# Multiplying zeros on TensorE where it would wait, in an eight-layer kernel

## What was changed

A tile of 128x512 bf16 zeros is filled at the start, and `keep_busy` multiplies it by itself n times into a PSUM bank that nothing reads at that time. Calls of it are put into TensorE's list ahead of waits. Nothing that the kernel computes is changed, and no other engine's list but one fill on GpSimd.

```diff
+        self.blank = sb("blank", [P, BANK], BF16)
...
+    def keep_busy(self, pe, bank, n):
+        for _ in range(n):
+            pe.matmul(bank, self.blank[:, 0:P], self.blank[:], start=True, stop=True)
...
 load_stream:
+            pool.memset(core.blank[:], 0.0).then_inc(filled, 1)
...
+        def _(pe):
+            pe.wait_ge(filled, 1)
+            core.keep_busy(pe, core.psum[:, 0:BANK], 14)
 boundary:
+                core.keep_busy(pe, idle, 6)
+                for n in range(n_pow):
+                    pe.wait_ge(pow_in, n + 1)
+                    core.keep_busy(pe, idle, 6 if n < n_pow - 1 else 4)
                 for n in range(nt):
                     pe.wait_ge(source_ready, n + 1)
...
+                core.keep_busy(pe, idle, 3)
 causal_attention:
                 last.then_inc(low_ready, 1)
+                core.keep_busy(pe, ps[:, TB + 1, :], 3)
                 pe.wait_ge(low_sb, 1)
...
+            core.keep_busy(pe, ps[:, TB + 1, :], 8)
             pe.wait_ge(k_padded, 1)
             turn(k_pad, range(KCH), TPB, 0, ktr_ready)
+            core.keep_busy(pe, ps[:, TB + 1, :], 9)
             pe.wait_ge(q_padded, 1)
...
+            core.keep_busy(pe, ps[:, YB, :], 3)
             pe.wait_ge(kT_sb, 1)
...
                 if h + 2 < NH:
                     score(h + 2)
+                core.keep_busy(pe, ps[:, YB, :], 2)
                 pe.wait_ge(probs_ready, h + 1)
 shared_attention (ahead of its waits, in order): 2, 4, 3, 4, 2
 selective_lora (the same): 12, 16, 2, 5, 2, 2
 Tables.pe_sums (delta prologue):
+        self.core.keep_busy(pe, self.before_g, 36)
         pe.wait_ge(self.g_ready, 1)
...
+        self.core.keep_busy(pe, self.before_g, 10)
         pe.wait_ge(self.parts_ready, 1)
 delta_heads:
         tables.pe_inputs(pe)
+        core.keep_busy(pe, T[:, 0], 12)
         pe.wait_ge(s["x_hi"], 1)
...
         def a_transpose(g, m):
+            if g == 0:
+                core.keep_busy(pe, L[:, 0], 4 if m else 24)
             pe.wait_ge(s["act_ready"], 2 * g + m + 1)
 (a_back and a_gate: 4 each where g == 0)
```

More of the change, by code:

```diff
@@ L154, in _ @@
         def _(pool):
+            pool.memset(core.blank[:], 0.0).then_inc(filled, 1)
             pool.memset(core.minus_half[:], -0.5).then_inc(filled, 1)
-            pool.wait_ge(filled, 1)
+            pool.wait_ge(filled, 2)
+        @block.tensor
+        def _(pe):
+            pe.wait_ge(filled, 1)
+            core.keep_busy(pe, core.psum[:, 0:BANK], 14)
 def boundary(core, tag, close=True, open_=True, rms=None, loads=()):
@@ L168, in boundary @@
         tr = st.ps([P, nt, BANK])
+        idle = st.ps([P, BANK])
         chain_s, pow_in, pow_out, source_ready, tr_ready, weight_in = st.sems(
@@ L982, in shared_attention @@
         qkp, vp, ptp, op_, otp, yp = bank(R), bank(), bank(), bank(), bank(), bank()
+        idle = yp[:].rearrange("p t d -> p (t d)")
         sp_ = st.ps([P, TPB, BANK])[:, :, 0:S]
@@ L1004, in _ @@
             last.then_inc(v_ready, 1)
+            core.keep_busy(pe, idle, 2)
             pe.wait_ge(qk_sb, 1)
@@ L1008, in _ @@
                           stop=True).then_inc(scores_ready, 1)
+            core.keep_busy(pe, idle, 4)
             for t in range(TPB):
@@ L1113, in selective_lora @@
         tile = lambda n: slice(n * P, (n + 1) * P)
+        idle = outp[:].rearrange("p n d -> p (n d)")
         block = st.block()
@@ L1132, in _ @@
             last.then_inc(shift_ready, 1)
+            core.keep_busy(pe, idle, 12)
             pe.wait_ge(shift_sb, 1)
@@ L1138, in _ @@
             last.then_inc(proj_ready, 1)
+            core.keep_busy(pe, idle, 16)
             pe.wait_ge(onehot_ready, 1)
@@ L1146, in _ @@
             last.then_inc(deb_ready, 1)
+            core.keep_busy(pe, idle, 5)
             pe.wait_ge(xd_ready, 1)
@@ L1282, in banks @@
         self.cTp = T[0:SPLIT, 0, 0:S]
+        self.before_g = T[:, 0]
     def pe_inputs(self, pe):
@@ L1512, in a_back @@
         def a_back(g):
+            if g == 0:
+                core.keep_busy(pe, L[:, 0], 4)
             at("unit_ready", g)
```

## The program it belongs to

```python
x = L0_attn_x                                   # (4, 256, 256)
x = x + LN(causal_attention_rope(LN(x)))        # 16 heads of 16, 4 key heads, low-rank q and kv
x = x + LN(moe16(LN(x)))                        # 16 experts, top 2 by softmax, and a shared expert
x = x + LN(gated_delta_net(LN(x)))              # 32 heads, short convolutions, a scan over time, a dense FFN
x = x + LN(selective_lora(LN(x)))
x = x + LN(single_head_attention(LN(x)))
x = x + LN(moe8(LN(x)))                         # 8 experts, top 2 by sigmoid, and shared experts
x = x + LN(causal_attention_bias(LN(x)))        # 16 heads of 16, biases, RMS norm first
x = x + LN(moe16(LN(x)))
```

## Where the time went without the edit

| what | before |
|---|---|
| median of 3 runs | 924.52 us (920.86 to 928.48) |
| the profiled execution's own time | 926.98 us |
| its span, slowest core (core 4) | 925.1 us |
| spans of the 8 cores | 909.7 to 925.1 us |
| mean granted TensorE clock of the cores | 0.824 to 0.873 |
| TensorE busy (PE) | 758.9 us, 82% |
| VectorE busy (DVE) | 549.2 us, 59% |
| ScalarE busy (ACT) | 373.5 us, 40% |
| GpSimd busy (POOL) | 117.6 us, 13% |

### Its profile

How to read it: one execution, slowest core, us unless ns; L and a number is a source line. 1 busy time by engine, 2 the same in 40 slices (tenths; PEclk the granted TensorE clock), 3 DMA queues, 4 the chain that set the end, 5 groups by cost and what they waited for, 6 DMA issues and landing times. The chain is left out here.

```text
span 925.1 us, 17745 instructions; the slowest of 8 cores (909.7 to 925.1 us)
## 1 busy us (share of the span) xinstructions
PE 758.9 (82%) x7146; PEld 671.8 (73%) x7154; DVE 549.2 (59%) x1249; ACT 373.5 (40%) x844; POOL 117.6 (13%) x99
## 2 busy tenths in 40 slices
PE   3996999338999999999999995644679999499397
PEld 2784898237898898989898984632379999368196
DVE  3433798785576767675868442464278888544134
ACT  1331665224546354545544431430157666112032
POOL 1000000523224040422222000000000000200000
PEclk9555899558799999999999977665779999655599
DMA  1001573300101102010100000310056664100573
GB/s 43 1 1 41 162 164 75 96 30 23 54 2 54 53 20 70 9 63 19 54 18 2 19 2 18 102 57 26 3 165 195 189 177 132 49 1 0 158 195 93
DMA packets 54410, 60.88 MB, mean 66 GB/s; under 512 B 8389, under 2 KB 43834, under 8 KB 54202
## 3 DMA queue, kind: packets, MB, share of 16 engines
q1 hardware_dynamic: 54330, 59.75, 22.4%
HBM read 59.61 MB, written 0.13 MB: 65 GB/s over the span
## 5 line engine op out<-in xcount | busy, mean ns | idle before, releaser
L1766 ACT COPY dh_Z<-psum 128x256 f32<-128x256 f32 x96 | 35.1, 373 | 116.1 <-PE psum L1557 113.6
L1909 DVE SCALAR_TENSOR_TENSOR dh_conv<-psum,dh_w,dh_conv 128x255 f32<-128x255 f32 (+2 forms) x144 | 60.1, 473 | 27.2 <-ACT dh_conv L1728 26.6
L258 POOL TENSOR_TENSOR b_rstd<-b_ve,minus_half 128x2 f32<-128x2 f32 (+1 forms) x18 | 12.5, 697 | 480.1 <-DVE b_ve L208 478.3
L459 PE MATMUL psum<-m_x_h,m_w_h 128*128 128x256 f32 x308 | 64.7, 292 | 0.6 <-DVE m_w_l L544 0.6
L459 PE MATMUL psum<-m_x_l,m_w_h 128*128 128x256 f32 x308 | 63.6, 289 | 0.0
L459 PE MATMUL psum<-m_x_h,m_w_l 128*128 128x256 f32 x308 | 63.2, 287 | 0.0
L528 ACT ACTIVATE m_silu<-psum 128x256 f32<-128x256 f32 (+1 forms) x104 | 36.9, 355 | 57.7 <-PE psum L459 57.5
L1967 DVE COPY_PREDICATED dh_ZT<-dh_masks,psum 128x256 f32<-128x256 int32 x96 | 43.3, 490 | 25.7 <-PE psum L1591 24.2
L1557 PE MATMUL psum<-ident,dh_ZT 128*128 128x128 f32 x384 | 53.7, 286 | 3.6 <-DVE dh_ZT L1967 3.4
L1581 PEld LDWEIGHTS psum<-dh_Z,dh_AT 64*64 64x64 f32 (+1 forms) x1408 | 46.4, 133 | 10.5 <-ACT dh_Z L1766 8.0
L1591 PE MATMUL psum<-dh_ZT,dh_X 64*64 64x32 f32 (+2 forms) x1408 | 51.9, 218 | 1.2 <-ACT dh_X L1774 1.1
(11 more groups left out here) (404 smaller groups left out, 1885.4 us busy)
## 6 DMA issues: line engine op xcount, KB each, us to landing
m_w<-in_ffn SPq DMA_DIRECT2D x50, 384.0 KB, 3.2
m_w_all<-in_ffn SPq DMA_DIRECT2D x50, 256.0 KB, 4.5
dh_w<-in_w_head SPq DMA_DIRECT2D x8, 780.0 KB, 4.3
m_w_down<-in_ffn SPq DMA_DIRECT2D x38, 128.0 KB, 4.2
dh_w_gate<-in_w_gatehead SPq DMA_DIRECT2D x8, 384.0 KB, 4.9
dh_w_out<-in_w_ohead SPq DMA_DIRECT2D x8, 384.0 KB, 3.1
df_w<-in_ffn SPq DMA_DIRECT2D x6, 384.0 KB, 7.2
m_w_down<-in_ffn SPq DMA_DIRECT2D x32, 64.0 KB, 3.3
```

The source lines that it names most:

```text
L258: pool.tensor_tensor(rstd[:], ve[:], core.minus_half[:, 0:nt], ALU.pow).then_inc(pow_out, 1)
L459: last = pe.matmul(gu[:, j % GUS, g, :], a[:, g * KC + k], b[:, k, :], start=n == 0 and k == 0, stop=n == len(products) - 1 and k == KC - 1)
L1766: act.copy(packed(Z[:, q * GH:(q + 1) * GH, :], m), pairs(L[:, q, :].rearrange("p (n c) -> p n c", n=GH), m, 0)).then_inc(s["z_ready"], 1)
L1909: last = dve.scalar_tensor_tensor(out, src, tap_of(m, c, TAPS - 1 - back), out, ALU.mult, ALU.add)
```

## A guess before measuring

Both head loops were taken as bound by TensorE at half its clock. Savings in loops, bias projections and other low-clock pieces summed to 57 us, less 6 and 8 us: 43 us, so 881 us, range 860 to 908 us.

## Measured

The edit saved 3.5% of the run time.

The kernel takes 892.65 us (median of 4 runs, 889.23 to 903.86) against 924.02 us before (4 runs): a ratio of 0.9646, 95% interval 0.9616 to 0.9676, which is 33 us at 924 us. Medians in this document are over all executions of a kernel, ratios over the undisturbed ones alone. The forecast was 881 us. The profiled execution of after took 889.23 us; its cores span 874.6 to 887.1 us (909.7 to 925.1 before), at a mean granted clock of 0.936 to 0.954 (0.824 to 0.873 before).

A forecast was written before the change was run, and what follows sets the result against it.

The forecast's parts named there:

- That the fills lift the clock and the real products then run faster: TensorE's low-clock stretches: zeros fill the waits, real products may run at full clock, and TensorE's own path there halves.
- The rival: Head loops: clock stays at 0.50, 64 zero products cost 28 us against 5 won elsewhere; about 947 us, chance of slower 0.06.
- The loops: Rope and bias head loops: heads fall from 2.96 to about 1.92 and 2.0 to 1.45 us, saving 16-17 and 8-9 us.
- The bias projections: Projections of the bias attention, 14.59 busy us at a granted clock of 0.50, were to give about 7 us.
- The small pieces: Other low-clock stretches, such as attention ends, delta prologue, selective layer and first expert chunks: an estimated 25 us in all.

## Afterwards

### Why the prediction was right in kind and too large

The main cause of the gain is the clock at which TensorE runs its own bound stretches: on the core that was read, the two head loops and the bias projections went from a granted 0.50 (1.2 GHz) to 1.00 (2.4 GHz). A rope head fell from 2.97 to 2.04 us and a bias head from 2.01 to 1.54, and the two head attentions give 27.6 of the 34.8 us by which the stages differ. That it is the zeros in the loop that hold the clock was shown by taking them out alone: on every core it then fell back inside the loops and stayed down, and the kernel took 904.65 us instead of 892.65. That they cannot do it alone was shown by leaving only them in: 941.57 us, no gain over before, and in the traced execution two of eight cores per loop ran at the half rate, zeros included. With the zeros of the two head attentions alone, inside the loops and ahead of them, both loops ran at the full clock on all eight cores (905.25 us); with all the other zeros alone neither loop kept it (907.86 us). The Trainium skill, "TensorE: Matmul & The Clock Gate", section "What's actually happening", calls the low clock the default state, which activity releases; the trace agrees in part: the loops stand at 1.00 once the zeros are in them, but before the change TensorE was busy for 24.00 of 24 us in the rope loop and stood at 0.50 all the same.

**That the fills lift the clock and the real products then run faster: right.** The rival, a clock that stays at 0.50 under the zeros and about 947 us, is what happened with the loops' zeros alone, on two of the eight cores per loop; with the fills ahead of the loop it happened on none.

**The loops, 16 to 17 and 8 to 9 us: too large; this is the step that failed by most.** Measured as the median of eight cores they gave 12.7 and 5.6 us, 18.3 instead of about 25. Two sizes were off. First, a head does not halve: with the loops' zeros taken out it took 1.65 us at the full clock, not 1.48, and 1.15 in the bias loop, not 1.00. From start to start the six 16-column products went from 1.13 to 0.59 us, but the transposes only from 0.70 to 0.39, the scores from 0.72 to 0.42 and the mask from 0.41 to 0.25. With the zeros, forecast at 0.44 us a pair and measured at 0.44, a head came to 2.04 and not 1.92. Second, the forecast read the slowest core and took the whole loop to be at the half clock. Four of the eight cores had run the first rope heads at 1.65 us before the change already; their rope loop was 43.3 to 43.6 us long and not 47.9, so that they had less to win. The bias loop was entered at the full rate on all eight, with 0.52 to 0.54 us a score, and heads of 2.01 us followed within the first six. On the core that the forecast read, the loops gave 14.8 and 6.7 us.

**The bias projections, about 7 us: right, 6.7.** It could have been 9.3: with the zeros of the attention taken out and those of the boundaries kept, the stretch to the first score took 15.0 us instead of 17.6, since eight and nine zeros stand ahead of transposes for which TensorE did not wait.

**The small pieces, 25 us, less 14 for zeros that overrun and for stretches that stay low: about right in the net, 9.5, which is in part luck.** Neither size had been worked out from rows, and their errors nearly cancel: the rope prologue gave 3.4, the delta prologue 2.4, the selective layer 2.6, the single-head attention 2.7 and the 8-expert layer 1.1 us, 12.2 in all; the start lost 1.1, the first expert layer 1.1, and the end of the bias attention 0.5, 2.7 in all. The two expert layers are within what runs differ by: with only the loops' zeros taken out the first took 78.6 us instead of 80.8, with only the attentions' zeros taken out the 8-expert layer 126.0 instead of 124.6. The 25 was too high, in part because a full clock is worth little where another engine holds the chain: in the delta prologue the first product that needs VectorE's tables started 20.65 us behind the boundary's transposes before and 20.42 after. And the clock was low again behind waits that were left unfilled: 1.17 us of wait at the end of the rope loop, then the output projection at 2.08 us as before; 3.09 us ahead of the first expert layer, in which TensorE waited for SyncE to issue weight loads, then its first chunks at the half rate.

So the terms came to 18.3 + 6.7 + 9.5 = 34.5 us where 43 was forecast, against 33 us by the timed ratio: most of what was missing is the loops. What is left open: why the loop's own mix of products does not hold the clock. The runs show that it does not, and that it does with two zero products per head; they do not show whether less would do. Open is also why the clock fell on two cores whose bias loop, with the zeros in it alone, had been entered at the full rate.

### What to carry to other kernels

An engine that is busy all the time may still run at half its rate: compare the time of one known product in that stretch with the same product elsewhere before calling a loop engine-bound. If the clock is what is low, this kernel needed two things, and neither did it alone on every core: filler ahead of the loop, and enough of it inside to hold the clock. Filler in a loop that the engine bounds is paid in full, so weigh it: here a head at the full clock went from 1.65 to 2.04 us by it, still less than the 2.97 at half. Elsewhere put filler only where the profile shows a wait on that engine: ahead of work that was ready it costs its own time, and where another engine's chain sets the end it buys nothing.

### What the runs showed of the hardware that was not expected

The clock fell inside a loop in which the profile shows no idle time of TensorE: with the loops' zeros out, core 2 was busy 4.00 of 4 us in each stretch while the granted clock went from 1.00 over 0.83 to 0.50. The Trainium skill, "TensorE: Matmul & The Clock Gate", section "Why this matters for your kernels", ties a drop in mid-kernel to idle gaps between bursts of matmuls; here the measurement decides, and a gap was not needed.

When the clock falls or rises differs from core to core of one execution, with the same instructions: without the loops' zeros the rope loop kept its clock for 0 to 8 heads at 1.65 us, and with the loops' zeros alone two cores of eight were slow through the whole rope loop and two others through the bias loop.

The granted clock reads 1.00 in front of a core's first record of it, whatever the clock was. With the loops' zeros alone, core 1 has no record before 112.25 us: its rope loop reads 1.00, and yet holds only 87 products in 24 us against the 164 of core 0 at 1.00, with every product at its half-rate time. Before the change core 4 reads 1.00 up to its first record at 16.29 us too, while four products of 256 columns take 2.0 us from 12.27 to 14.27 us, and 1.06 us after the change. The mean clocks of such cores are therefore too high, as the 0.872 and 0.873 of cores 1 and 5 before the change, whose rope heads took 2.97 us as well. The section "Seeing it yourself" of the same page of the Trainium skill warns against trusting single clock records; here it was the missing record that misled, and the duration of a known product is the safer reading.
